# First attention of a two-layer kernel: the key projection as three products of rounded parts and rests

### What does this kernel compute?

```python
def _L0_xattn_ref(q, k, v, w_q, b_q, w_k, b_k, w_v, b_v, w_o, b_o):     # k = v = ctx, 32 items x 128 rows x 256
    qh = _split(q @ w_q + b_q, B, L)                                    # 16 heads of 16 columns
    kh = _split(k @ w_k + b_k, B, L)                                    # the key projection: ctx @ w_k
    vh = _split(v @ w_v + b_v, B, L)
    scores = jnp.einsum('bhqd,bhkd->bhqk', qh, kh) * scale
    attn = jax.nn.softmax(scores, axis=-1)
    out = jnp.einsum('bhqk,bhkd->bhqd', attn, vh)
    return out.transpose(0, 2, 1, 3).reshape(B, L, D_MODEL) @ w_o + b_o
...
x = x + jnp.tanh(g_xattn[0]) * _L0_xattn_ref(_layernorm(x, axis=-1), ctx_1024, ctx_1024, ...)
x = x + jnp.tanh(g_ffn[0]) * _L0_ffn_ref(_layernorm(x, axis=-1), ...)           # 8 experts, the best 2 of them
x = x + jnp.tanh(g_xattn[1]) * _L1_xattn_ref(_layernorm(x, axis=-1), ctx_1024, ctx_1024, fside_BxS2_0, ...)
x = x + jnp.tanh(g_ffn[1]) * _L1_ffn_ref(_layernorm(x, axis=-1), ...)
```

### What does the change do?

From item 3 of the first attention on, the keys are computed by `thrice` as well: for each of the two output chunks m, the 128 columns of the weight's rounded part and rest stand as the stationary operand, and the context's rounded part and rest, 128 columns, as the moving one. Items 0 to 2 stay as they were. The weight `k0` is split beside `v0`, both at step 1; the rest is written over the weight itself. The keys now wait for GpSimd's rest of the context, for which the values waited before.

```diff
-        for n, name in enumerate(("v0",)):
+        for n, name in enumerate(("v0", "k0")):
             split[name] = [rounded(f"{name}_hi", attention_used + n * C * D, C, D),
                            nc.alloc_sbuf_tensor_at(f"{name}_lo", [P, C, D], F32R, offset=w_at + 4 * C * D * WEIGHTS.index(name))]
...
-        hi_a, lo_g = track("hi_a", "v0 o1 v1 dv", 1), track("lo_g", "v0 o1 v1 dv", 1)
+        hi_a, lo_g = track("hi_a", "k0 v0 o1 v1 dv", 1), track("lo_g", "k0 v0 o1 v1 dv", 1)
...
-            parts = ("v0",) if A else ("o1", "v1", "dv")
+            parts = ("k0", "v0") if A else ("o1", "v1", "dv")
...
+                    if A and i >= ctx_first:
+                        if i == ctx_first:
+                            pe.wait_ge(lo_g.sem, lo_g.at(0, "v0"))
+                        pe.wait_ge(ctx_g.sem, ctx_g.at(i, "lo"))
+                        for m in range(C):
+                            last = thrice(ps[bank][:, m * P:(m + 1) * P],
+                                          [part[:, :, m * P:(m + 1) * P] for part in split["k0"]], (c_hi, c_lo))
+                        last.then_inc(kv_p.sem, 1)
+                        return
                     for m in range(C):
                         for c in range(C):
                             last = nc.tensor.matmul(ps[bank][:, m * P:(m + 1) * P], wk[:, c, m * P:(m + 1) * P],
...
-                    if (1 if A else 0) <= k < len(parts) + (1 if A else 0):
-                        name = parts[k - 1 if A else k]
+                    for name in parts if A and k == 1 else parts[k:k + 1] if not A and k >= 0 else ():
                         pool.wait_ge(hi_a.sem, hi_a.at(0, name))
                         nc.gpsimd.tensor_tensor(split[name][1][:, :, :], w[name], split[name][0][:, :, :], ALU.subtract)\
                             .then_inc(lo_g.sem, 1)
```

### What does the profiler show before the change?

One profiled execution on the slowest core, in us unless ns is written; L12 is line 12 of the kernel. 1 busy time (PEld: TensorE's weight loads), 2 busy tenths in 40 slices (PEclk: granted clock), 3 DMA queues, 4 the chain that ended last, 5 costly groups with the idle time before them and its releaser, 6 DMA issues.

```text
span 1391.8 us, 38216 instructions
## 1 busy us (share of the span) xinstructions
PE 1317.8 (95%) x14806; PEld 1164.8 (84%) x14806; DVE 928.8 (67%) x2484; ACT 796.7 (57%) x1759; POOL 708.4 (51%) x712
## 2 busy tenths in 40 slices
PE   7999999998899999999999978999999999899898
PEld 5788888886899999999999957888888898645476
DVE  4888888885576555655654047988888897412287
ACT  4666666662567777776775435555555555323354
POOL 2456566553377777877874043555555552200131
PEclk9999999997999999999999969999999999899999
DMA  6665454442667767767777512611111110499911
GB/s 196 225 226 170 151 171 159 162 157 96 208 201 224 221 217 221 227 222 222 227 227 246 243 44 84 238 49 47 48 48 47 48 40 17 156 404 430 371 58 69
DMA packets 103618, 237.24 MB, mean 170 GB/s; under 512 B 8976, under 2 KB 85904, under 8 KB 91024
## 3 DMA queue, kind: packets, MB, share of 16 engines
q1 hardware_dynamic: 97296, 218.02, 45.4%
q0 software_dynamic: 6144, 16.79, 3.8%
HBM read 173.96 MB, written 60.82 MB: 169 GB/s over the span
## 4 chain that ended last, share of the span: by engine, by line
PE 85%; DVE 7%; DMA 4%; issue 2%; ACT 2%; SPq 1%; POOL 0%; ACTq 0%; DVEq 0%; PEldq 0%; POOLq 0%
PE ps L1508 13%; PE psT L1493 6%; PE ps L590 6%; PE psT L576 5%; PE psS L567 5%; PE ps L782 5%; PE ps L730 4%; PE ps L603 3%; PE psS L1493 3%; PE ps L1493 3%; PE ps L654 2%; PE ps L744 2%; PE ps L715 2%; PE psT L582 2%; PE ps L1746 2%
## 5 line engine op out<-in xcount | busy, mean ns | idle before, releaser
L1461 POOL TENSOR_TENSOR wb_lo<-arena,wb_hi 128x2048 fp32r<-128x2048 f32 x64 | 297.5, 4649 | 98.4 <-ACT wb_hi L1581 98.4
L576 PE MATMUL psT<-arena 32*128 32x128 f32 x2048 | 155.5, 287 | 1.6
L1508 PE MATMUL ps<-wb_hi,hT_hi 128*128 128x256 f32 x528 | 153.6, 291 | 2.0 <-DVE hT_lo L1634 2.0
L567 PE MATMUL psS<-arena 32*128 32x256 f32 x1024 | 149.6, 402 | 1.3 <-ACT arena L940 0.7
L1508 PE MATMUL ps<-wb_hi,hT_lo 128*128 128x256 f32 x528 | 148.3, 281 | 0.0
L1508 PE MATMUL ps<-wb_lo,hT_hi 128*128 128x256 f32 x528 | 148.2, 281 | 0.0
L576 PEld LDWEIGHTS psT<-arena 32*128 32x128 f32 x2048 | 131.2, 190 | 11.9 <-issue 11.7
L1146 POOL TENSOR_TENSOR arena<-arena,eps_sb 128x1 f32<-128x1 f32 x96 | 23.8, 248 | 227.3 <-DVE arena L1020 138.8
L1581 ACT CAST wb_hi<-arena 128x1024 fp32r<-128x1024 f32 x128 | 130.6, 1045 | 12.3 <-DMA arena<-w_dram 12.3
L567 PEld LDWEIGHTS psS<-arena 32*128 32x128 f32 x1024 | 93.7, 190 | 14.9 <-issue 11.5
L1646 DVE TENSOR_TENSOR arena<-ps,arena 128x512 f32<-128x512 f32 (+1 forms) x39 | 25.4, 650 | 116.5 <-PE ps L1508 76.0
(11 more groups left out here) (375 smaller groups left out, 3938.2 us busy)
## 6 DMA issues: line engine op xcount, KB each, us to landing
arena<-wset_dram SPq DMA_DIRECT2D x24, 2048.0 KB, 14.7
xs_rows<-arena SPq DMA_DIRECT2D x33, 1024.0 KB, 8.3
arena<-w_dram SPq DMA_DIRECT2D x32, 1028.0 KB, 5.9
arena<-w_dram SPq DMA_DIRECT2D x32, 1024.0 KB, 6.0
arena<-w_dram SPq DMA_DIRECT2D x7, 2052.0 KB, 12.8
w_sb<-xs_rows SPq DMA_DIRECT2D x33, 256.0 KB, 2.7
xs_rows<-arena SPq DMA_DIRECT2D x33, 256.0 KB, 5.6
arena<-ctxT_dram SPq DMA_DIRECT2D x63, 128.0 KB, 2.3
```

Of the source, the lines that this page charges most:

```text
L567: last = nc.tensor.matmul(psS[:, b, c * D:(c + 1) * D], qT[p, k % 3, c, :], kbd[p, k % 3, c, :, :], start=A, stop=A or c == 1, skip_group_ ...
L576: nc.tensor.matmul(psT[:, b, j * P:(j + 1) * P], kbd[p, (k - 1) % 3, c, par, :], qT[p, (k - 1) % 3, c, :], start=j == 0, stop=False, skip_ ...
L1461: nc.gpsimd.tensor_tensor(wb_lo[:, u % 2, part], wb_raw[:, u % 2, part], wb_hi[:, u % 2, part], ALU.subtract).then_inc(w_g.sem, 1)
L1508: last = nc.tensor.matmul(ps[5][:, t * D:(t + 1) * D], hp[:, f, t * P:(t + 1) * P], wp[:, f, :], start=f == 0 and t == 0 and n == 0, stop= ...
```

### What were the times without the change?

| | |
|---|---|
| time, median of 3 runs | 1389.26 us (1386.69 to 1397.17) |
| the profiled execution's own time | 1393.8 us |
| its span | 1391.8 us |
| TensorE matmul (PE) busy | 1317.8 us, 95% of the span |
| TensorE weight load (PEld) busy | 1164.8 us, 84% |
| VectorE (DVE) busy | 928.8 us, 67% |
| ScalarE (ACT) busy | 796.7 us, 57% |
| GpSimd (POOL) busy | 708.4 us, 51% |
| share of the chain that ended last: PE, DVE, DMA | 85%, 7%, 4% |

### Faster or slower?

Slower: a run takes 1.5% more time than it did.

The changed kernel takes 1415.78 us (median of 10 runs, 1409.15 to 1428.65) where the kernel before takes 1393.89 us (10 runs, 1384.73 to 1403.38). The three runs that the forecast started from, with their median of 1389.26 us, are among the ten. The ratio is 1.0152, with a 95% interval of 1.0112 to 1.0193: slower by 21 us (16 to 27). The profiled execution has a span of 1410.4 us, 18.6 us more than before.

What follows compares the result with a forecast made beforehand. The prediction took TensorE to bound the kernel where the change acts. Starting from 1389.3 us, it added 10.7 us (0.37 us more per item over 29 items) for 1400 us, range 1388 to 1441 us.

Steps and rivals of the forecast that it cites:

- TensorE bounds the first attention: First attention, steady state: waits run through TensorE, so the key projection's change counts almost in full for each of 29 items.
- a product is priced by its weight load: Key projection: twelve rounded products at 105 ns (88 to 118) take 1.26 us, 0.37 us more per item, +10.7 us.
- nothing off TensorE's path changes: First attention: GpSimd's rest of the context lands at 164.5 us, before the keys reading it start at 170.1 us.
- the split of one more weight: Once at the start: a ScalarE copy and a GpSimd subtraction may cost 1 to 2 us; none counted.
- A rate as slow as that of plain products: Key projection: rounded 128-column products take two records, 0.22 us; twelve take 2.67 us, kernel ends at about 1441 us.
- A price of 64 ns: Key projection: weight loads hidden down to 64 ns per product; the kernel would end at about 1386 us.

### Why was the prediction right in its direction and too small in its size?

The forecast was 1400 us, slower by 10.7 us, with a range of 1388 to 1441 us; a change within 1% was given a chance of 0.53, a slowdown by more than 1% one of 0.45. The kernel became slower by 21 us, 1.5%, and takes 1415.78 us. So the less likely of the two came, and about half of the slowdown was foreseen. That the time lies inside the range is luck: the top of the range was there for a case that did not happen. Of the 15.8 us by which the time itself was missed, 4.6 us are the starting point, 1389.3 us from three runs, where ten runs gave 1393.89 us.

**The main cause.** The twelve rounded key products of an item take 1.34 us where the four plain ones took 0.89 us, because each of them loads its own 128x128 weights and stands 112 ns behind the last, while its 128 columns would pass in about half of that (256 columns pass in 118 ns). With 64 columns in each product the price stayed at 112 ns; with weights of 64 columns it fell to 64 ns. Over 29 items this is 13 us. With the two side effects below taken away, the kernel still took 1.0068 times the time before, 9.5 us more (4.7 to 14.4). The Trainium skill says in TensorE: Matmul & The Clock Gate, section LDWEIGHTS (loading the stationary operand), that a weight load takes as many nanoseconds as it has columns, divided by 1.2; by that one would estimate 107 ns for 128 columns and 53 ns for 64. The 112 ns of these runs come near the first, and the 64 ns lie 11 ns above the second.

**Right: TensorE bounds the first attention, so its terms count once for each item.** The granted clock stayed at 1.00 in the steady state, and the keys' 0.45 us more came back in the item time: with the side effects taken away an item took 10.31 us on average, against 9.83 us before.

**Right in kind, low in size: a product is priced by its weight load.** It was taken as 105 ns and measured 112 ns, which makes 13 us out of the 10.7 us. The low figure came from four records of plain products with only 8 columns, which take 0.35 us of the chain and so were read as 88 ns apart. But the chain counts them from 165.71 us, where the product ahead ends, and their first weight load had begun at 165.44 us. By the starts of the loads in the kernel before (start us, us, engine, line, operation) the four stand 110 ns apart, from 165.44 to 165.88 us:

```profile
165.44 0.53 PEld L737 LDWEIGHTS ps<-wg_sb,arena 128*128 128x128 f32 x4
165.88 0.73 PEld L744 LDWEIGHTS ps<-w_sb,arena 128*128 128x128 f32 x4
```

So nearly the whole price, 110 of 112 ns, could have been read from the trace before.

**Wrong: nothing off TensorE's path changes.** GpSimd's rest of the context was indeed early enough in the steady state. But GpSimd collided elsewhere. VectorE's normalised rows wait for rank counts that come behind the keys on TensorE; GpSimd's bias addition follows from an earlier result and does not move with the keys. Before, in the item looked at, the rows were done 0.01 us ahead of the bias addition; with keys that take 0.45 us more, they ran into it and took up to 0.97 us instead of 0.41 us in 15 items, on the chain that TensorE waits for. With GpSimd's bias addition held back until the rows were done, all rows took 0.42 us or less, and 27 items took 5.4 us less. The Trainium skill says in SBUF — State Buffer, section Who interferes with whom, that VectorE and GpSimd share a pair of ports, that a tensor_scalar of VectorE can take both, and that the one of the two that comes later is then blocked for the whole instruction. The trace agrees that one of the two is held up: the rows are a tensor_scalar, and in the 15 items they ended 0.15 or 0.16 us after the bias addition, while in eleven others they kept their 0.41 us and the addition took up to 0.90 us instead of 0.72 us. That the later one is the one held up is not shown: in twelve of the 15 items as in all eleven others the record of the rows starts about 0.1 us ahead of the addition's.

**Wrong: the split of one more weight costs nothing that need be counted.** It was put at 1 to 2 us and left out of the sum; it cost some 4.8 us. Item 3's keys waited 2.25 us for GpSimd, which had two weights and the context to split, and the granted clock fell to 0.61 behind the gap. From a product of TensorE ahead of this place to the first normalised rows the changed kernel took 20.49 us, the kernel before 15.27 us; with item 3 left plain and the split one step later, it was 15.27 us again. Of these 5.2 us an estimated 0.45 us are item 3's own longer keys. In both kept traces with the later split the clock was low at another place as well, between 20 and 25 us (0.50 and 0.56), which made the start some 3 us longer and hid part of the gain. No other trace shows this, and the later split acts only behind it; why it happens is open.

**The two side effects together are about as large as the products.** With both removed the ratio went from 1.0152 to 1.0068, which is 12 us, against the 9.5 us that are left. One at a time their removal gave 1.011 and 1.0114, whose intervals overlap with that of the change itself; that each has a part is shown by the traces (5.4 us and some 4.8 us), that both together do by the times.

**The rivals.** A rate as slow as that of plain products, 1441 us, did not occur: at that rate the twelve products would take 2.67 us, and they took 1.34 us. A price of 64 ns, 1386 us, did not occur with weights of 128 columns either.

One thing is left open: at the last normalised rows of the first attention the two traces stand 23.2 us apart (344.83 and 368.03 us), at the end of the program 18.6 us. The later stages gave back 4.6 us in this pair, and no run looked into that.

### What carries over to other kernels?

A split into three rounded products multiplies the weight loads, so compare the columns of a product with the load of its weights first. In this kernel, with 256 columns, six such products took 0.71 us where two plain products of the same size, in another line of the item, take 0.96 us; with 128 columns twelve took 1.34 us where four plain ones had taken 0.89 us. The chain of waits counts a block from the end of the work ahead of it, under which its first load may have begun (0.35 us for four loads that took 0.44 us): read a price from the starts. When one engine's block grows, look at the instructions that wait for it and ask what of another engine's they will now run into; an instruction that ends 0.01 us before another engine's begins is a warning. A one-time preparation is on the path if the first user needs it at once: give it a step of lead.

### What did the runs show of the hardware that was not expected?

A VectorE operation on 128x256 numbers that takes 0.41 us alone took 0.97 us beside a GpSimd addition of 0.73 us, and ended 0.16 us after it; in other items of the same trace it kept its 0.41 us, and the addition took 0.89 us. And TensorE's granted clock can fall while its matmul is busy almost throughout: with 24 products of 64 columns in each item it was busy for 243 of 250 us, and the granted clock over this stretch was 0.92, against 1.00 with twelve products of 128 columns and 1.00 with 24 of 128 columns, half of them with weights of 64; one stretch of 8 us that begins behind such a block had 0.68. With 64 columns it is one execution.
